# Loads of image strips and of the pooling pieces in parts of two rows, released by different steps of the strip, in a convolution and window-attention kernel

**Profile.** One profiled execution on the slowest core, in us unless ns is written; L12 is line 12 of the kernel. 1 busy time (PEld: TensorE's weight loads), 2 busy tenths in 40 slices (PEclk: granted clock), 3 DMA queues, 4 the chain that ended last, 5 costly groups with the idle time before them and its releaser, 6 DMA issues. The chain is left out here.

```text
span 4747.4 us, 222701 instructions
## 1 busy us (share of the span) xinstructions
PE 4326.1 (91%) x98530; PEld 2588.2 (55%) x98530; DVE 3097.1 (65%) x12792; ACT 2724.8 (57%) x4570; POOL 1580.2 (33%) x1335
## 2 busy tenths in 40 slices
PE   0899999999999999989999999999999999366998
PEld 0555555555555555555555555555555555136766
DVE  0577777776777777767777777777777777136333
ACT  4566666666666666666666666655555555002444
POOL 2333434443434344433343444333333443000000
PEclk9999999999999999999999999999999999666999
DMA  9222222222222222222222222211111111863999
GB/s 287 99 92 94 91 85 86 94 94 92 93 94 94 81 88 93 94 92 94 93 89 85 89 94 94 85 57 58 59 59 56 51 58 48 230 251 120 340 340 336
DMA packets 286090, 549.32 MB, mean 116 GB/s; under 512 B 14864, under 2 KB 229296, under 8 KB 270448
## 3 DMA queue, kind: packets, MB, share of 16 engines
q1 hardware_dynamic: 283088, 521.95, 32.3%
q10 hardware_dynamic: 288, 13.11, 1.3%
q0 software_dynamic: 1792, 0.52, 0.2%
HBM read 358.30 MB, written 176.16 MB: 113 GB/s over the span
## 5 line engine op out<-in xcount | busy, mean ns | idle before, releaser
L487 POOL TENSOR_TENSOR rstd<-vare,minus_half 128x16 f32<-128x16 f32 x256 | 742.1, 2899 | 2050.8 <-DVE vare L673 2050.8
L748 PE MATMUL bank<-xt,conv_w 64*32 64x512 f32 (+1 forms) x18432 | 1119.0, 595 | 3.4 <-issue 2.0
L682 DVE SCALAR_TENSOR_TENSOR act_h<-bank,rstd,ffn_b 128x64 f32<-128x64 f32 x4096 | 797.0, 275 | 5.9 <-PE bank L748 5.4
L691 DVE SCALAR_TENSOR_TENSOR x<-bank,x_b,xt 128x512 f32<-128x512 f32 x512 | 350.8, 745 | 668.0 <-PE bank L748 667.8
L554 ACT ACTIVATE hid<-bank,conv_b 128x512 f32<-128x512 f32 x256 | 161.9, 684 | 940.4 <-PE bank L748 940.4
L491 POOL TENSOR_TENSOR prob<-prob,rden 128x512 f32<-128x512 f32 x512 | 517.9, 1043 | 321.5 <-DVE rden L653 321.5
L660 DVE BATCH_NORM_STATS2 stats<-x1t 128x6 f32<-128x64 f32 x4096 | 543.2, 212 | 108.7 <-ACT x1t L567 105.0
L748 PEld LDWEIGHTS bank<-xt,conv_w 64*32 64x32 f32 x18432 | 378.4, 105 | 422.6 <-issue 392.0
L748 PE MATMUL bank<-xw,g_w 128*128 128x512 f32 x1024 | 535.8, 626 | 20.1 <-POOL xw L495 18.4
L637 DVE TENSOR_REDUCE mx<-bank 128x8 f32<-128x512 f32 x512 | 329.9, 686 | 259.1 <-PE bank L748 259.1
L748 PE MATMUL bank<-x1t,colb 128*64 128x512 f32 x1024 | 469.8, 602 | 7.0 <-ACT act_h L572 7.0
(11 more groups left out here) (142 smaller groups left out, 6192.5 us busy)
## 6 DMA issues: line engine op xcount, KB each, us to landing
xt<-in_x SPq DMA_DIRECT2D x240, 640.0 KB, 5.1
out<-stage SPq DMA_DIRECT2D x256, 512.0 KB, 8.1
xg<-in_x SPq DMA_DIRECT2D x96, 1024.0 KB, 8.5
mode_columns<-zs SPq DMA_DIRECT2D x256, 160.0 KB
work<-mode_columns SPq DMA_DIRECT2D x40, 1024.0 KB, 10.6
xs<-in_x SPq DMA_DIRECT2D x8, 4096.0 KB, 20.4
w<-in_w ACTq DMA_DIRECT2D x2, 6400.0 KB, 54.7
xt<-in_x SPq DMA_DIRECT2D x8, 1152.0 KB, 5.4
```

Of the source, the lines that this page charges most:

```text
L487: pool.tensor_tensor(rstd[:, q], vare[:, q], minus_half[:], ALU.pow).then_inc(rstd_ok[q], 1)
L682: last = v.scalar_tensor_tensor(out=act_h[:, q, h, a * C:a * C + C], in0=bank[B_F[q][a]][:, h * C:h * C + C], scalar=rstd[:, q, h, a:a + 1 ...
L691: last = v.scalar_tensor_tensor(out=x1[:, :, at], in0=bank[B_A[q][k]][:].rearrange("c (h w) -> c h w", h=WS), scalar=x1_b[:], in1=xt[par][ ...
L748: return p.matmul(o, l, r, start=start, stop=stop, skip_group_check=True)
```

**Timings so far.**

| quantity | value |
| --- | --- |
| time before, median of 3 runs | 4729.85 us (4724.43 to 4732.71) |
| profiled execution, its own time and its span | 4749.68 us, 4747.4 us |
| busy TensorE (matmul), VectorE, ScalarE, GpSimd | 91%, 65%, 57%, 33% |
| stretch 1000 to 2000 us: TensorE busy, DMA share, bytes moved | 97.3%, 0.27, 92 GB/s |
| stretch 3200 to 3900 us (last pair): TensorE busy, DMA share, bytes moved | 97.6%, 0.19, 57 GB/s |
| one load of `x`, 640 KB, issue to landing (two per strip) | 5.1 us |
| one load of `xg`, 1024 KB, issue to landing (one per strip) | 8.5 us |

**Computes.**

```python
qk = conv1x1(x, qk_w, qk_b); v = conv1x1(x, v_w, v_b)
attn = softmax(einsum('ntc,nsc->nts', to_windows(q), to_windows(k)) * SCALE)
attn_out = conv1x1(from_windows(einsum('nts,nsc->ntc', attn, to_windows(v))), out_w, out_b)
gap = x.mean(axis=(2, 3))
gate = sigmoid(relu(gap @ se1_w.T + se1_b) @ se2_w.T + se2_b)
attn_out = attn_out * gate[:, :, None, None]
ms = conv1x1(relu(conv3x3(x, ms1_w) + ms1_b), ms2_w, ms2_b)
x1 = x + attn_out + ms
out = x1 + fc2(gelu(fc1(layernorm(x1))))          # layer 0
y = dht_2d(mix(dht_2d(out)[:, :, :20, :20], w1))  # layer 1
y = gaussian_smoothing_4d(y / (H * W)) * mask
```

**Patch.** A load of `x` for a strip was two transfers of five rows, issued together at the start of the strip before; it is now five transfers of two rows, and all but the first wait for a step of the strip that is being computed: the values of the first half (`v_ps[0]`), its scores (`s_ps[0]`), the components (`z_ps[1]`) and the scores of the second half (`s_ps[1]`). The piece for the gate was one transfer of eight rows, issued right behind the load of `x` in the strip that sums it up; it is now four transfers of two rows, issued in the strip before and released by the last sum (`sum_ok`), the convolution (`c_ps`), the first transposes (`p_ps[0]`) and the attention (`a_ps[0]`). Only at the first strip of a pair are all four issued at its start. The counts that the readers wait for follow. No byte more or less is loaded.

```diff
--- before.py
+++ after.py
@@ -328,7 +328,8 @@
 
         ALL = PAIRS * STRIPS
         ROWS = WS + 2
-        IN = 2 * 16
+        PIECES_X = 5
+        IN = 16 * PIECES_X
         TIMES = STRIPS // 2
 
         xt = [sb(f"xt{i}", [128, ROWS, W]) for i in range(2)]
@@ -426,22 +427,25 @@
             sp.dma_start(colb[:], t["k_colb"]).then_inc(consts_in, 16)
             sp.wait_ge(zero_row, 1)
 
-            def load(pair, s, par):
-                if s == 0:
+            def load(pair, s, par, piece):
+                r0 = s * WS - 1
+                low, high = 2 * piece, 2 * piece + 2
+                if s == 0 and piece == 0:
                     sp.dma_start(xt[par][:, 0, :], zrow[:]).then_inc(x_in[par], 16)
-                    sp.dma_start(xt[par][:, 1:ROWS, :], x_pair[pair, :, 0:ROWS - 1, :]).then_inc(x_in[par], 16)
-                elif s == STRIPS - 1:
-                    sp.dma_start(xt[par][:, 0:ROWS - 1, :], x_pair[pair, :, H - ROWS + 1:H, :]).then_inc(x_in[par], 16)
+                    return
+                if s == 0 and piece == 1:
+                    low = 1
+                if s == STRIPS - 1 and piece == PIECES_X - 2:
+                    high = ROWS - 1
+                if s == STRIPS - 1 and piece == PIECES_X - 1:
                     sp.dma_start(xt[par][:, ROWS - 1, :], zrow[:]).then_inc(x_in[par], 16)
-                else:
-                    r0, half = s * WS - 1, ROWS // 2
-                    sp.dma_start(xt[par][:, 0:half, :], x_pair[pair, :, r0:r0 + half, :]).then_inc(x_in[par], 16)
-                    sp.dma_start(xt[par][:, half:ROWS, :], x_pair[pair, :, r0 + half:r0 + ROWS, :])\
-                        .then_inc(x_in[par], 16)
-
-            def gap_piece(pair, s):
-                sp.dma_start(xg[:], x_pair[pair, :, s * WS:s * WS + WS, :].rearrange("c h w -> c (h w)"))\
-                    .then_inc(xg_in, 16)
+                    return
+                sp.dma_start(xt[par][:, low:high, :], x_pair[pair, :, r0 + low:r0 + high, :]).then_inc(x_in[par], 16)
+
+            def gap_piece(pair, s, piece):
+                rows = slice(2 * piece, 2 * piece + 2)
+                sp.dma_start(xg[:].rearrange("c (h w) -> c h w", h=WS)[:, rows, :],
+                             x_pair[pair, :, s * WS + 2 * piece:s * WS + 2 * piece + 2, :]).then_inc(xg_in, 16)
 
             def store(c2):
                 n = c2 - 1 if isinstance(c2, int) else sp.snap(c2 - 1)
@@ -452,22 +456,44 @@
                         "k g (r c) -> k (g r) c", r=4)).then_inc(z_out, 16)
 
             def strip(n1, par, s, following, since=2, until=2):
-                c2, c1, _, _ = counts(sp, n1)
+                c2, c1, c0, _ = counts(sp, n1)
+                if s == STRIPS - 1:
+                    pair = following
+                elif following is None:
+                    pair = PAIRS - 1
+                else:
+                    pair = following - 1 if isinstance(following, int) else sp.snap(following - 1)
+                at = (s + 1) % STRIPS
+                if since >= 1:
+                    sp.wait_ge(x1_ok[1], c1)
                 if until >= 2:
-                    if since >= 1:
-                        sp.wait_ge(x1_ok[1], c1)
-                    if s == STRIPS - 1:
-                        load(following, 0, 1 - par)
-                    elif following is None:
-                        load(PAIRS - 1, s + 1, 1 - par)
-                    else:
-                        load(following - 1 if isinstance(following, int) else sp.snap(following - 1), s + 1, 1 - par)
-                if following is not None:
+                    load(pair, at, 1 - par, 0)
+                if following is not None and s == 0:
                     if since >= 1:
                         sp.wait_ge(sum_ok, c1)
-                    gap_piece(following, s)
+                    for piece in range(4):
+                        gap_piece(following, 0, piece)
+                if until >= 2:
+                    sp.wait_ge(v_ps[0], c0)
+                    load(pair, at, 1 - par, 1)
+                    sp.wait_ge(s_ps[0], c0)
+                    load(pair, at, 1 - par, 2)
+                    if since >= 2:
+                        sp.wait_ge(z_ps[1], c2)
+                    load(pair, at, 1 - par, 3)
+                    sp.wait_ge(s_ps[1], c0)
+                    load(pair, at, 1 - par, 4)
                 if since >= 2:
                     store(c2)
+                if following is not None and s < STRIPS - 1:
+                    sp.wait_ge(sum_ok, c0)
+                    gap_piece(following, s + 1, 0)
+                    sp.wait_ge(c_ps, c0)
+                    gap_piece(following, s + 1, 1)
+                    sp.wait_ge(p_ps[0], c0)
+                    gap_piece(following, s + 1, 2)
+                    sp.wait_ge(a_ps[0], c0)
+                    gap_piece(following, s + 1, 3)
 
             def turn(pair, n):
                 pass
@@ -477,7 +503,8 @@
                 store(n1 - 1)
                 sp.wait_ge(z_out, 32 * (ALL + 1))
 
-            load(0, 0, 0)
+            for piece in range(PIECES_X):
+                load(0, 0, 0, piece)
             all_strips(sp, strip, turn, drain)
 
         @block.gpsimd
@@ -544,7 +571,7 @@
                     sc.activation(prob[:, q, a], prob[:, q, a], ACT.Exp).then_inc(s_exp[q][a], 1)
 
             def gap_sum(s, n1):
-                sc.wait_ge(xg_in, sc.snap(n1 * 16) if not isinstance(n1, int) else n1 * 16)
+                sc.wait_ge(xg_in, sc.snap(n1 * 64) if not isinstance(n1, int) else n1 * 64)
                 column = sums[:, s:s + 1] if isinstance(s, int) else sums[:, bass.ds(s, 1)]
                 sc.activation(xg[:], xg[:], ACT.Copy, accum_out=column).then_inc(sum_ok, 1)
 
```

**Effect.** Run time stayed within half a per cent, up by 0.26%.

| quantity | before | after |
| --- | --- | --- |
| time, median of 20 runs each | 4730.62 us (4724.43 to 4736.14) | 4742.49 us (4734.24 to 4754.10) |
| ratio, 95% interval | | 1.0026 (1.0019 to 1.0033) |
| profiled execution, its own time and its span | 4749.68 us, 4747.4 us | 4745.35 us, 4743.1 us |

The changed kernel is slower, by 12 us. The first trace of before does not show it: its execution lies 13 us above the slowest of the 20 timed ones, so a second trace of before (4736.41 us) was taken with the experiments, and differences are read against that one.

A forecast was written before the change was run, and what follows sets the result against it. The prediction took TensorE, busy 97% of the stretch, to set the pace, with no engine work removed. Its one gain, 0.08 x 96 = 8 us from spreading the gate pieces, gave 4722 us, range 4685 to 4750 us.

The forecast's parts named there:

- The mechanism: In stretched strips: TensorE's holes are instruction loads sharing the DMA engines with data; about 115 us over 128 strips.
- the hole that the prediction was worked out from: In a stretched strip: TensorE stands still 0.64 us inside equal small matmuls, waiting only for its own instructions.
- the new releases take nothing from the path: Loads in the strips: the last part of x lands near 1521.5, GpSimd cuts windows from 1524.32, about 3 us slack.
- The rival: Gate pieces beside feed-forward and attention: one more 0.64 us hole in every third strip, 20 us, 4750 us; slower: chance 0.23.
- The term of 8 us: Strips with gate pieces: spreading them takes away half of their 0.16 us a strip, 0.08 x 96 = 8 us gained.

**Why the prediction was wrong.**

The prediction was 4722 us, 8 us faster than before; the kernel took 4742.49 us and was 12 us slower. The main cause: the parts of `x` that wait for steps of the strip put their last traffic beside the second values, the first taps of the convolution and the first feed-forward block, and in that block TensorE's own instructions arrive later. With that release alone undone (the five parts issued at the start of the strip, all else as in the changed kernel) the ratio to the kernel before went from 1.0026 to 0.9972, that is from 12 us slower to some 13 us faster; in the traces the strips were 17.3 us shorter, 14.8 us of it in the feed-forward. The holes of over 0.2 us in the first feed-forward (stretches in which TensorE stands still inside a run of equal small matmuls) went from 32 to 9. With the release of `x` alone, and the gate's pieces loaded whole, the kernel was 6.4 us slower than before (4742.07 against 4735.68 us).

- **The mechanism was half right.** The prediction took the holes for late instruction loads that share the DMA engines with the data. That they wait for instruction loads the traces bear out: nine in ten of the larger holes in runs of 64x64 matmuls end 1.2 to 1.6 us after a 16 KB instruction load has ended. That data makes these loads late holds for the holes that moved with the traffic, in the first feed-forward and the second values, and not for the hole that the prediction was worked out from (0.64 us in the attention): in ten microseconds up to its end and a little beyond (2566 to 2576 us in the trace) the only packet was a load of instructions. In a second trace of the kernel before, all 20 larger holes of the attention, 20 us in sum, had no data traffic in the six microseconds before their end: spreading data could not take these away. The Trainium skill ("Runtime: NRT & Kernel Launch", section "Instruction fetch mechanics") says that a sequencer streams its instructions in 16 KiB blocks through a DMA queue of its own, and that the cost of a block's boundary is mostly hidden. The trace agrees on the blocks (756 loads, 12.39 MB); of the cost, the holes of over 0.2 us alone leave some 58 us in sight in the changed kernel. Runs of small matmuls use up 260 instructions in 2.2 us, and 99 in 100 loads start over 3.3 us behind the one before.
- **The step that failed: "the new releases take nothing from the path".** The prediction asked of the parts of `x` only whether they land before their reader. They do: in the changed kernel the last lands near 1515.9 and GpSimd cuts windows at 1520.59. It did not ask beside which of TensorE's stretches they would land, although it put that very question for the gate's pieces. Traffic is not taken away by spreading; it is moved. In the two microseconds ahead of the store of the components, beside the second scores and values, the DMA share rose from 0.00 to 0.38, and in the 3.5 us behind, beside the first taps and the first feed-forward, from 0.38 to 0.68. The second values stayed free of holes; those of the first taps and first feed-forward came to 0.27 us a strip, against 0.14 us without the release.
- **The rival named the wrong loads.** The prediction's way to a slower kernel, 4750 us, was that the gate's parts bring holes to feed-forward and attention. It priced 32 more holes of 0.64 us. In four released parts they do raise the larger holes in the attention from 20 to 31 (0.25 us a strip for 0.19 us), but those at the first feed-forward fall from 13 to 3, with a burst that ends some 2.5 us earlier. In sixteen transfers with the same releases the attention has 21, so place alone does not make these holes. With the gate's parts alone changed the kernel took 4735.58 us against 4735.68 us.
- **The term of 8 us was mis-sized.** It priced the spreading of the gate's pieces at half of what the last pair, which has none, is faster by (0.16 us a strip). Alone that spreading gave 0.1 us, with an interval from 4.7 us faster to 3.8 us slower. Together with `x` in five parts at the start of the strip it gave some 13 us. Which loads stand together decides, and a difference of two means of 12 and 19 strips, in one trace, could not carry such a term: the strips of two traces of the same kernel differed by 11 us in sum.
- **A small cost at the start was left out.** The first strip's load in parts holds up the first windows: 7.37 us from the first issue to the windows instead of 6.74 us (6.47 us in the second trace of before). The end of the first convolution comes 2.8 us later than in the second trace of before; not all of that is the load, since the first issue itself moves by a microsecond or two from trace to trace.
- **What stays open.** The 12 us are sure from 20 runs each, and their split into start, strips and end is not. The single trace of the changed kernel has strips only 2.9 us longer than the second trace of before, and its holes are level with those of before (0.82 us a strip against 0.79 and 0.89 us): what it loses at the first feed-forward and in the attention (0.07 us a strip each) it wins back in other stretches, half of it beneath the first scores. The place of the loss is thus shown against the kernel with the release undone, not against the kernel before. Why parts of one row cost more than parts of two (4757.13 us against 4738.70 us, ratio 1.0038, where two rows gave 1.0015) is open. How a data transfer delays an instruction load was not isolated: the recorded loads are not drawn out by it (in the changed kernel 1.00 us in the median with the DMA engines under 5% busy, 0.97 us with 60 to 90%).

**What to carry to other kernels.**

Where an engine is fed with many small instructions, a load that nothing waits for can still cost time: before moving it, see which stretch it will run beside, and keep traffic off the stretches that use up instructions fastest. Before pricing a hole as the fault of data traffic, look whether any data moved beside it. Spread a burst so that it ends before such a stretch, not so that it reaches into it; here `x` at the strip's start with the gate's pieces behind the feed-forward was some 25 us better than both spread. Measure each part of a combined change alone, since here one part gained and the other lost.

**What the runs showed of the hardware that was not expected.**

- In the first scores, beneath the loads of `x`, the kernels with two transfers of 640 KB have 9 to 21 holes of over 0.2 us, and all with five or more transfers have none, at the same bytes. Beneath two transfers the DMA engines were 99% busy for some 3 us (the gate in four released parts, from the first values on), beneath five 97%, 81%, 94% and 61% in successive microseconds (the changed kernel, `x` not released).
- The other way round, transfers of 32 partitions issued at the strip's start with a megabyte behind them (eight of 160 KB) made the kernel 1.18% slower, while sixteen transfers of 64 KB for the gate, released over the strip, made it 0.16% faster.
- TensorE's instructions came late without any data traffic too: the 20 larger holes of the attention in the second trace of before, 1.0 us each in the mean, had none in the six microseconds before they ended.
